# Gate weights loaded one block ahead, degrees kept from the conversion, bias sums on VectorE, symmetry tested on TensorE

### Which function is being tuned?

```python
# L1
h = elu(_gat_heads(x, mask, W1, a1)); x1 = transpose(h, (1, 0, 2)).reshape(n, -1)
out = elu(_gat_heads(x1, mask, Wo[None], ao[None])[0])
x = x + (relu(out @ lin1_w + lin1_b) @ lin2_w + lin2_b)
h = maximum(layernorm(x), 0)                     # the state that L2 starts from
# L2
for _ in range(5):
    s_in, s_out = state @ in_W.T + in_b, state @ out_W.T + out_b
    a = concatenate([A @ s_in, A.T @ s_out, state], axis=-1)
    r, z = sigmoid(a @ r_W.T + r_b), sigmoid(a @ z_W.T + z_b)
    h_hat = tanh(concatenate([A @ s_in, A.T @ s_out, r * state], axis=-1) @ h_W.T + h_b)
    state = (1 - z) * state + z * h_hat
```

### Which lines change?

Degrees: `g.degree` keeps the row sums that ScalarE makes while it converts `A`, for the whole program. With `sides` = 1, GpSimd multiplies the identity by them, and three matmuls with a matrix of ones spread them over the partitions, at the end of the gate stage; ScalarE copies them out.

Bias: VectorE adds up the four weight blocks times their bias columns in `summed`, and six matmuls by a column of ones add over the partitions. The biases r, z and h go straight to their place by DMA, in six transfers of 128 single numbers.

Weights: `win`, `wst` and `bcol` have room of their own and are loaded in `mlp_norm` of L1. In the gate stage the folded products now come first, and behind each of the four groups of them up to three tiles of the state are turned and split.

Symmetry: in `elu8`, behind each tile's transposes, TensorE makes 11 matmuls of a block of `A` with the same block of `AT`, all added up in one bank of 128 columns. The diagonal's sum is compared with the sum of the degrees; both are equal only if `A` equals its transpose. The test in `mlp_norm` is gone.

```diff
-        adj.degree = so.sb("degree", [128, NT], F32)
+        adj.degree = g.degree
...
+        if check_symmetry:
+            both = s.ps("both", [128, 512], F32)
+            agree, surplus = s.sb("agree", [128, 128], F32), s.sb("surplus", [128, 3], F32)
+            agree_mm, less_ok, less_mm, sym_ok = (s.sem(k) for k in ("agree_mm", "less_ok", "less_mm", "sym_ok"))
...
+            if check_symmetry:
+                c.done(dve.tensor_reduce(surplus[:, 0:1], g.degree[:, :], axis=AX.X, op=ALU.add))
+                dve.wait_ge(agree_mm, 1)
+                c.step(dve.tensor_tensor(agree[:, :], both[:, 0:128], g.ident[:, :], ALU.mult))
+                c.step(dve.tensor_reduce(surplus[:, 1:2], agree[:, :], axis=AX.X, op=ALU.add))
+                dve.tensor_tensor(surplus[:, 2:3], surplus[:, 0:1], surplus[:, 1:2], ALU.subtract).then_inc(less_ok, 1)
+                dve.wait_ge(less_mm, 1)
+                c.step(dve.tensor_reduce(surplus[0:1, 0:1], both[0:1, 256:384], axis=AX.X, op=ALU.add))
+                dve.tensor_scalar(g.symmetric[:, :], surplus[0:1, 0:1], 0.5, None, ALU.is_le).then_inc(sym_ok, 1)
...
+                if check_symmetry:
+                    for q in range(NT):
+                        mm = pe.matmul(both[:, 0:128], g.A[:, t, q * 128:(q + 1) * 128], g.AT[:, t, q * 128:(q + 1) * 128],
+                                       start=t + q == 0, stop=t + q == 2 * (NT - 1))
+            if check_symmetry:
+                mm.then_inc(agree_mm, 1)
+                pe.wait_ge(less_ok, 1)
+                pe.transpose(both[0:1, 256:384], surplus[:, 2:3], g.ident[:, :]).then_inc(less_mm, 1)
...
-        if check_symmetry:
-            diff = s.sb("diff", [128, NT, N], F16)
-            most = s.sb("most", [128, 4], F32)
-            v, most_ok, all_ok = s.sem("v"), s.sem("most_ok"), s.sem("all_ok")
-
         @block.gpsimd
         def _(pool):
             for t in range(NT):
                 pool.tensor_tensor(g.x[:, t, :], g.x[:, t, :], b2[:, :], ALU.add).then_inc(xb_ok, 1)
-
-        if check_symmetry:
-            @block.gpsimd
-            def _(pool):
-                pool.wait_ge(most_ok, 1)
-                pool.partition_all_reduce(most[:, 1:2], most[:, 0:1], 128, RMAX).then_inc(all_ok, 1)
...
-            if check_symmetry:
-
-                c = Chain(dve, v)
-                c.step(dve.tensor_tensor(diff[:, :, :], g.A[:, :, 0:N], g.AT[:, :, 0:N], ALU.subtract))
-                dve.tensor_reduce(most[:, 0:1], diff[:, :, :], axis=AX.XY, op=ALU.max).then_inc(most_ok, 1)
-                dve.wait_ge(all_ok, 1)
-                c.step(dve.tensor_scalar(g.symmetric[:, :], most[0:1, 1:2], 0.0, None, ALU.is_le))
...
+def gate_weights(nc, g, d, tag, sides, pre, gw, bias, deg, nm):
+
+    win, wst, bcol = pre
     with ExitStack() as ctx:
         s = Scope(nc, ctx, "gate" + tag)
-        win = s.sb("win", [128, 2, 2, D], F32)
-        wst = s.sb("wst", [128, 6, 3 * D], F32)
-        bcol = s.sb("bcol", [128, 2, 2], F32)
-        brow = s.sb("brow", [1, 3 * D], F32)
         one16 = s.sb("one16", [128, 128], F16)
+        summed = s.sb("summed", [128, sides, 3 * D], F32)
+        if sides == 1:
+            spread = s.sb("spread", [128, NT, 128], F16)
         bank = [s.ps(f"bank{i}", [128, 512], F32) for i in range(8)]
-        w_in, one_ok, g_mm, hi_ok, lo_ok, own_ok, b_mm, b_ok, d_mm, d_ok, turned, nhi, nlo = (
-            s.sem(k) for k in ("w_in", "one_ok", "g_mm", "hi_ok", "lo_ok", "own_ok", "b_mm", "b_ok", "d_mm", "d_ok",
-                               "turned", "nhi", "nlo"))
+        b_in, one_ok, spread_ok, g_mm, own_hi, own_lo, hi_ok, lo_ok, added, b_mm, b_ok, d_mm, d_ok, turned, nhi, nlo = (
+            s.sem(k) for k in ("b_in", "one_ok", "spread_ok", "g_mm", "own_hi", "own_lo", "hi_ok", "lo_ok", "added",
+                               "b_mm", "b_ok", "d_mm", "d_ok", "turned", "nhi", "nlo"))
         block = s.block()
         HALF = 3 * D // 2
         prods = [(side, k, n) for side in range(sides) for k in range(2) for n in range(2)]
+        per = -(-NT // len(prods))
+        group = [range(n * per, min(NT, (n + 1) * per)) for n in range(len(prods))]
         own = 2 * sides
-        n_in = 16 * 10
         counts = [(side, c) for side in range(sides) for c in range(3)]
+
+        def terms(side):
+            return [(sd, o) for sd in ((side,) if sides == 2 else (0, 1)) for o in range(2)]
 
         @block.sync
         def _(sp):
-            for i, name in enumerate(("in_W", "out_W")):
-                sp.dma_start(win[:, i, :, :], d[name].rearrange("(k p) o -> p k o", p=128)).then_inc(w_in, 16)
-            for i, name in enumerate(("r_WT", "z_WT", "h_WT")):
-                sp.dma_start(wst[:, :, i * D:(i + 1) * D],
-                             d[name].rearrange("(k p) o -> p k o", p=128)).then_inc(w_in, 16)
-            for i, name in enumerate(("in_b", "out_b")):
-                sp.dma_start(bcol[:, i, :], d[name]).then_inc(w_in, 16)
             for i, name in enumerate(("r_b", "z_b", "h_b")):
-                sp.dma_start(brow[:, i * D:(i + 1) * D], d[name].unsqueeze(0)).then_inc(w_in, 16)
+                for o in range(2):
+                    sp.dma_start(bias[:, sides, 2 * i + o:2 * i + o + 1],
+                                 d[name][o * 128:(o + 1) * 128].unsqueeze(1)).then_inc(b_in, 16)
+            sp.wait_ge(b_in, 16 * 6)
 
         @block.gpsimd
         def _(pool):
             pool.memset(one16[:, :], 1.0).then_inc(one_ok, 1)
+            if sides == 1:
+                pool.tensor_tensor(spread[:, :, :], g.ident16[:, :].unsqueeze(1).broadcast_to([128, NT, 128]),
+                                   g.degree[:, :].unsqueeze(2).broadcast_to([128, NT, 128]),
+                                   ALU.mult).then_inc(spread_ok, 1)
 
         @block.tensor
         def _(pe):
-
-            pe.wait_ge(one_ok, 1)
-            for n, (side, c) in enumerate(counts):
-                a, w = CHV[c]
-                if n >= 2:
-                    pe.wait_ge(d_ok, n - 1)
-                for t in range(NT):
-                    mm = pe.matmul(bank[6 + n % 2][:, 0:w], one16[:, :], (g.AT, g.A)[side][:, t, a:a + w],
-                                   start=t == 0, stop=t == NT - 1)
-                mm.then_inc(d_mm, 1)
-            for t in range(NT):
-                if t >= 4:
-                    pe.wait_ge(nlo, t - 3)
-                for f in range(2):
-                    mm = pe.transpose(bank[t % 4][:, f * 128:(f + 1) * 128], g.hT[:, f, t * 128:(t + 1) * 128],
-                                      g.ident[:, :])
-                mm.then_inc(turned, 1)
-            pe.wait_ge(w_in, n_in)
-            for side in range(sides):
-                terms = [(sd, o) for sd in ((side,) if sides == 2 else (0, 1)) for o in range(2)]
-                for m in range(6):
-                    for i, (sd, o) in enumerate(terms):
-                        mm = pe.matmul(bank[4 + side][:, m:m + 1], wst[:, 2 * sd + o, m * 128:(m + 1) * 128],
-                                       bcol[:, sd, o:o + 1], start=i == 0, stop=i == len(terms) - 1)
-                mm.then_inc(b_mm, 1)
-            for m in range(6):
-                mm = pe.matmul(bank[4][:, 8 + m:9 + m], brow[0:1, m * 128:(m + 1) * 128], g.ones[0:1, 0:1],
-                               start=True, stop=True)
-            mm.then_inc(b_mm, 1)
-            pe.wait_ge(nlo, NT)
             for n, (side, k, half) in enumerate(prods):
                 if n >= 4:
                     pe.wait_ge(lo_ok, n - 3)
-                terms = [(sd, o) for sd in ((side,) if sides == 2 else (0, 1)) for o in range(2)]
-                for i, (sd, o) in enumerate(terms):
-                    mm = pe.matmul(bank[n % 4][:, 0:HALF], win[:, sd, o, k * 128:(k + 1) * 128],
+                parts = terms(side)
+                for i, (sd, o) in enumerate(parts):
+                    mm = pe.matmul(bank[4 + n % 4][:, 0:HALF], win[:, sd, o, k * 128:(k + 1) * 128],
                                    wst[:, 2 * sd + o, half * HALF:(half + 1) * HALF],
-                                   start=i == 0, stop=i == len(terms) - 1)
+                                   start=i == 0, stop=i == len(parts) - 1)
                 mm.then_inc(g_mm, 1)
+                for t in group[n]:
+                    if t >= 4:
+                        pe.wait_ge(nlo, t - 3)
+                    for f in range(2):
+                        mm = pe.transpose(bank[t % 4][:, f * 128:(f + 1) * 128], g.hT[:, f, t * 128:(t + 1) * 128],
+                                          g.ident[:, :])
+                    mm.then_inc(turned, 1)
+            pe.wait_ge(nlo, NT)
+            for side in range(sides):
+                pe.wait_ge(added, len(terms(side)) * (side + 1))
+                for m in range(6):
+                    mm = pe.matmul(bank[3][:, 8 * side + m:8 * side + m + 1], summed[:, side, m * 128:(m + 1) * 128],
```

(124 more changed lines are left out.)

### What did one profiled run look like?

The page is one execution under the profiler, slowest core; times in us unless marked ns, Lnnn a source line. Parts: engine busy times, 40 slices in busy tenths (PEclk is TensorE's granted clock), DMA queues, the critical chain, the costliest instruction groups (busy, mean ns, idle before and its releaser), DMA issues. The chain is left out here.

```text
span 1208.7 us, 19260 instructions
## 1 busy us (share of the span) xinstructions
PE 1035.1 (86%) x7446; PEld 803.1 (66%) x7446; DVE 713.2 (59%) x1125; ACT 450.3 (37%) x760; POOL 258.3 (21%) x190
## 2 busy tenths in 40 slices
PE   4899974999995879888999999999999967568883
PEld 3688731899994458646747668576785745368883
DVE  4373267889894545185225645355463536599964
ACT  4631045576753420242223323233332324444532
POOL 1000003587980000050000000000000020167870
PEclk9799986999997789978799999999999988779997
DMA  7000010000000000101200000000000000000001
GB/s 291 8 1 1 1 37 0 2 1 0 0 2 28 1 0 1 41 23 32 64 1 1 1 0 0 0 0 0 0 0 1 1 16 5 0 2 1 0 2 47
DMA packets 13771, 18.39 MB, mean 15 GB/s; under 512 B 3485, under 2 KB 11576, under 8 KB 13698
## 3 DMA queue, kind: packets, MB, share of 16 engines
q1 hardware_dynamic: 13426, 17.20, 4.2%
q10 hardware_dynamic: 272, 0.26, 0.1%
HBM read 16.07 MB, written 1.39 MB: 14 GB/s over the span
## 5 line engine op out<-in xcount | busy, mean ns | idle before, releaser
L1216 DVE SCALAR_TENSOR_TENSOR gat8h_neg<-gat8h_row,gat_hj,g_AT 128x586 f16<-128x586 f32 (+1 forms) x176 | 146.9, 914 | 20.1 <-PE gat8h_ag L1072 15.6
L1063 PE MATMUL gat8h_ag<-gat8h_vv,gat8h_neg 128*128 128x260 f16 x792 | 146.1, 276 | 10.3 <-ACT gat8h_vv L1164 10.3
L1065 PE MATMUL gat8h_ag<-gat8h_vv,g_AT 128*128 128x130 f16 x792 | 141.3, 221 | 0.0
L2041 PE MATMUL steps_sums<-g_AT,ggnns_nm 128*128 128x512 f16 (+1 forms) x660 | 129.0, 354 | 7.7 <-DVE ggnns_nm L2266 4.8
L2068 PE MATMUL steps_gate<-steps_uv,ggnns_gw 128*128 128x512 f32 (+1 forms) x540 | 125.8, 372 | 0.0
L1434 DVE SCALAR_TENSOR_TENSOR gat3h_neg<-gat3h_row,gat_hj,g_AT 128x1354 f16<-128x1354 f32 x72 | 111.2, 1619 | 8.1 <-ACT gat3h_copied L1395 7.7
L1307 PE MATMUL gat3h_ag<-gat3h_vv,gat3h_neg 128*128 128x132 f16 x968 | 95.1, 225 | 17.9 <-POOL gat3h_neg L1352 9.7
L2041 PEld LDWEIGHTS steps_sums<-g_AT,ggnns_nm 128*128 128x128 f16 x660 | 63.4, 98 | 70.6 <-DVE ggnns_nm L2266 5.9
L2068 PEld LDWEIGHTS steps_gate<-steps_uv,ggnns_gw 128*128 128x128 f32 x540 | 95.6, 189 | 16.4
L1307 PEld LDWEIGHTS gat3h_ag<-gat3h_vv,gat3h_neg 128*128 128x128 f16 x968 | 90.7, 100 | 22.2 <-POOL gat3h_neg L1352 10.7
L1726 POOL TENSOR_TENSOR g_x<-g_x,g_m2b 128x256 f32<-128x256 f32 x11 | 7.5, 713 | 422.0 <-issue 422.0
(11 more groups left out here) (366 smaller groups left out, 1899.8 us busy)
## 6 DMA issues: line engine op xcount, KB each, us to landing
cos_space<-in_adj_dram SPq DMA_DIRECT2D x6, 677.0 KB, 16.2
cos_early<-in_adj_dram SPq DMA_DIRECT2D x4, 677.0 KB, 11.7
out_dram<-g_x SPq DMA_DIRECT2D x5, 256.0 KB
g_x<-in_x_dram SPq DMA_DIRECT2D x2, 512.0 KB, 5.5
l_mw<-in_L_lin_dram SPq DMA_DIRECT2D x2, 512.0 KB, 4.1
gates_wst<-in_r_WT_dram SPq DMA_DIRECT2D x1, 768.0 KB
gates_wst<-in_z_WT_dram SPq DMA_DIRECT2D x1, 768.0 KB
gates_wst<-in_h_WT_dram SPq DMA_DIRECT2D x1, 768.0 KB
```

What stands on the lines that cost most here:

```text
L1063: pe.matmul(out[:, 0:4 * V1], neg[c][:, t, off:off + 128], vv[e][:, t, 0:4, :], start=t == 0, stop=False)
L1065: pe.matmul(out[:, 2 * V1:4 * V1], g.AT[:, t, i * 128:(i + 1) * 128], vv[e][:, t, 4:6, :], start=False, stop=False)
L1216: dve.scalar_tensor_tensor(out=neg[c][:, t, 0:valid[c]], in0=line(c), scalar=hj[:, t, bass.ds(h, 1)], in1=g.AT[:, t, starts[c]:starts[c] + ...
L2041: mm = pe.matmul(sums[number[("sum", c, m)] % 2][:, 0:w], nm[p][:, t, f * 128:(f + 1) * 128], adj[:, t, a:a + w], start=t + p == 0, stop=t ...
```

### What were the times without the change?

| what | us |
|---|---|
| median of three runs (lowest, highest) | 1207.69 (1206.09, 1211.49) |
| the profiled execution's own time, and its span | 1210.49, 1208.7 |
| busy in the span: PE, DVE, ACT, POOL | 1035.1, 713.2, 450.3, 258.3 |
| mean granted clock of TensorE | 0.918 |
| `elu8`, first transpose to the next stage's first matmul | 386.7 to 405.7 |
| symmetry test in `mlp_norm`: VectorE's two passes | 521.2 to 544.8 |
| TensorE's first products beside it, without a gap | 521.2 to 542.8 |
| last operation of `mlp_norm` | 567.4 |
| gate stage, first to last operation (608.7: the steps begin) | 568.6 to 607.9 |

### What was expected?

The prediction took TensorE's order to bound the gate stage, and ScalarE to bound elu8. Its terms, 18 - 2 - 4 + 1 + 0.5 = 13.5 us saved, led to 1194 us, range 1187 to 1202.

### What happened to the run time?

Change in run time: -1.1%.

The changed kernel takes 1194.67 us (1192.59 to 1198.01, four runs), the kernel before 1208.74 us in the same rounds (four runs): a ratio of 0.9885, 95% interval 0.9867 to 0.9903, or 11.7 to 16.1 us less. The two profiled executions lie further apart, 1210.49 and 1193.63 us, as the one of before was slow for its kind: single executions of one kernel differ by up to 6 us (1205.8 to 1211.9 for the one before).

What follows compares the result with a forecast made beforehand.

Steps and rivals of the forecast that it cites:

- The gate stage: Between two barriers, TensorE's path without counts, weight wait and most bias matmuls: 21 to 22 us where 39 stood, 18 less.
- The wait for the weights: In the gate stage, TensorE's wait for the weights is taken out by the change: 1.3 us.
- The steps starting at the lower clock: After the gate stage's tail, nearly idle TensorE and one-column matmuls probably start the steps at lower clock: about 2 us lost.
- The first elu: In elu8, most of the 121 added short matmuls (about 0.1 us each, 12 in all) hides; 4 us lost.
- steadier work: In elu8, the added matmuls should raise TensorE's clock from 0.50, so that most of their 12 us hides.
- the lag behind ScalarE: In elu8, lag plus the closing chain of small operations costs 4 us together.
- A warmer next stage: The stage after elu8 may start at a warmer clock: 1 us back.
- The norm stage without the test: The symmetry test ended only 2 us behind TensorE's first products there; removing it gives about 0.5 us.
- The sum: All terms together, 18 - 2 - 4 + 1 + 0.5: 13.5 us less for the whole kernel.

### Why was the prediction right, and which of its terms were off?

The forecast was 1194 us, the measurement 1194.67. The main cause is the one it named, with one condition it left unsaid: some 17 us of TensorE's work, the degree counts and the bias products, left the path between two barriers, and this could be collected only because the weights were there when the stage began.

- **The gate stage, forecast 18 us less.** Right. It went from 39.8 us (38.9 in another trace of the same code) to 20.9. Single parts account for it. The bias products put back on TensorE made the stage 7.5 us longer (1201.89 us for the kernel); twelve further one-column records that carried the biases r, z and h had cost about 2.6 us before. The counts put back made it 6.7 us longer. The wait for the weights was 1.4 us in the profiled execution. Together this is 18.2 of the 18.9 us.
- **The wait for the weights, forecast as a term of 1.3 us.** As a difference to before this is right (1.4 us in the profiled execution, 0.1 in another trace of the same stage), as a price of the early load it is far off. The new stage begins with what needs the weights, and the counts that had lain over the transfers are gone. With them loaded in the stage again and all else as changed, TensorE first started 13 us after the first transfer was issued, and the kernel took 1208.0 us (1207.8 for the kernel before in the same rounds). Loaded early under the old order and with the old work they brought nothing either: 1208.03 us against 1207.3. The early load and the shorter stage are worth 14 us only together, and a sum of terms doesn't show this.
- **The steps starting at the lower clock, forecast 2 us lost.** Right, with 2 to 3 us in size: in the profiled execution the first 4.7 us of the steps ran at a granted clock of 0.50, and the steps took 393.7 us where they had taken 391.5. With 13 spare matmuls in the tail of the gate stage the clock was 1.00 there and the steps took 390.7 us (one execution). The forecast gave as reasons the nearly idle tail and the clock of 0.50 under one-column matmuls, and both stand ahead of the fall: the clock fell at about 587.6, behind 1.4 us of idling and 1.5 us of one-column products, and ahead of the last gap of 1.7 us. A last gap of 1.9 us behind dense products, in the kernel before, left it at 1.00. Which of the two, the first gap or the one-column products, weighs more here was not separated. The Trainium skill, "TensorE: Matmul & The Clock Gate", section "Part 1: The HAM clock gate", says that the low clock is the default and that activity releases it. The traces agree: 0.50 behind the tail with the gaps, 1.00 behind the filled one.
- **The first elu, forecast 4 us lost.** Mis-sized: its successor began 1.1 us later (406.8 against 405.7), which is the closing chain of VectorE and TensorE from 404.4 to 406.0; ScalarE's last operation ended at 404.5, 0.4 us earlier than before. I had priced a short f16 matmul at 0.1 us from the last attention's rows. At the full clock 11 of them took 0.78 us here, 0.07 each, so they filled gaps that ScalarE left, and the clock rose to 1.00 within the first 5 us. The forecast that steadier work would raise it held; the lag behind ScalarE that I had added did not come. The Trainium skill, "TensorE: Matmul & The Clock Gate", section "Back-to-back issue gap", gives about 81 ns from matmul to matmul for 128 columns in a stream of weight loads and matmuls; in the trace it is 56 ns (0.78 us less the 219 ns of the last one, over ten gaps), and the trace is what counts here.
- **A warmer next stage, forecast 1 us back.** Right in size, but not in mechanism, so that the size is luck: the lateness of 1.1 us had shrunk to 0.3 us when the second attention began to add up (450.2 against 449.9), yet the next stage did not start warmer. In both traces its matmuls begin at a granted clock of 0.50, and in both the clock rises at about 410, so the later start spends 3.3 us at the low clock where the earlier one spent 4.4, and the first 24 matmuls take 7.05 us in place of 7.62.
- **The norm stage without the test, forecast 0.5 us.** It gave nothing that can be told from chance: its first second-layer matmul starts 0.2 us later than before (542.8 against 542.6) and the gate stage at the same 568.9. VectorE's 23.6 us of test had lain beside TensorE's work. The test moved alone gave 1208.3 us against 1207.3, ratio 1.0002 (0.9990 to 1.0013). What it brought was room of 29,788 bytes in each partition; that the early load needed it was not shown.
- **The sum.** My terms gave 13.5 us and the timed difference is 14.1 (11.7 to 16.1). The profiled pair alone shows 16.9; with the faster of two traces of the old gate stage and of the steps behind it, the two stages give 18.0 - 3.3 = 14.7. The overrated elu (4 forecast, 1.1 measured) and the underrated loss in the steps (2 forecast, 2.2 to 3.3 measured) partly cancelled. That the forecast lies within 1 us of the result is partly luck.

The count's removal looks larger in the stage than in the time. With the degrees counted again the kernel took 1195.63 us, 1 us over the changed kernel by the medians and 3 by the ratios to before: 6.7 us more in the stage, 3.0 back in the steps, and the rest within what executions differ by. So of the 14 us the counts are worth 1 to 4, and the bias sums on VectorE 7 to 9.

Early loading alone, in the old gate stage, shortened the traced stage by 2.4 to 3.3 us but not the timed runs (1208.03 us). Most of it was when the clock fell and rose in single executions. Open is why the clock rose 2.8 us into the folded products in one execution and 6.0 us into them in another.

### What carries over to other kernels?

When a stage is cut by moving work off its busiest engine, ask what had been hidden under that work: here 13 us of transfers had been, and loading them one stage earlier was worth either nothing or all of the gain, depending on what else lay over them. Price one-column matmuls by their weight load, and at the lower clock (48 records took 8.8 us in the kernel with the bias sums put back). And look at what the shorter stage leaves at its end: a tail of gaps and one-column products is paid again by the first matmuls of the next stage, and in the one execution made with them 13 matmuls that nobody reads were enough to avoid it.

### What did the runs show of the hardware?

TensorE can be busy in every microsecond of the profile and still run at the low clock. With one-column f32 products the window 590 to 594 shows PE busy 4.00 of 4.00 us, PEld 3.98 and 4.00, and a granted clock of 0.50, in the kernel before and again with the bias sums put back; in both the clock was 1.00 as they began. Idling ahead of them is not needed for it: in the two old gate stages where no more than 0.1 us of idling stood between the transposes and these products (the symmetry test moved, without and with the weights loaded ahead) it fell as well. 48 such records took 7.7 and 7.9 us there, and 8.8 and 9.2 us behind a gap of 1.4 us, where it fell sooner.

GpSimd held VectorE up once. Of VectorE's three weighted additions (128x768, f32) one took 3175 ns beside GpSimd's spread of the degrees, which ran from 568.9 to 571.9, and the others 1018 and 1021:

```profile
L1976 DVE SCALAR_TENSOR_TENSOR gates_summed<-pre_wst,pre_bcol,gates_summed x3: 1018/1021/3175, 569.5 to 573.8; 128x768 f32<-128x768 f32 x3
...
L1905 POOL TENSOR_TENSOR gates_spread<-g_ident,g_degree x1: 2957/2957/2957, 568.9 to 568.9; 128x1408 f16<-128x1408 f16 x1
```

With GpSimd's operation removed, as in the kernel that counts the degrees again, all three took 1019 ns, and so they did where the transfers made VectorE start after GpSimd had ended. The Trainium skill, "SBUF — State Buffer", section "SBUF: two separate sides", says that a GpSimd operation which reads SBUF and a VectorE operation with two SBUF inputs exclude each other on a shared pair of ports for a whole instruction. The trace agrees: the excess of 2.15 us is about what was left (2.4 us) of GpSimd's 2.96 us when the addition came up at 569.5. It cost nothing here: from the first folded product to the one-column products it is 16.9 us with this delay and 16.9 us in the kernel that counts the degrees again, which has none.
